# A prologue rearranged in a two-layer graph network kernel: normalisation order, root products and preparation work

**Trace summary.** The page is one execution under the profiler, slowest core; times in us unless marked ns, Lnnn a source line. Parts: engine busy times, 40 slices in busy tenths (PEclk is TensorE's granted clock), DMA queues, the critical chain, the costliest instruction groups (busy, mean ns, idle before and its releaser), DMA issues.

```text
span 2273.4 us, 44052 instructions
## 1 busy us (share of the span) xinstructions
PE 1913.4 (84%) x13887; PEld 1426.1 (63%) x13888; DVE 1636.0 (72%) x5007; ACT 925.8 (41%) x1562; POOL 1534.2 (67%) x1615
## 2 busy tenths in 40 slices
PE   1557989889989898898888888899898889779997
PEld 1445555556666566666666665677776667557776
DVE  7678878787878677676776777776776778763545
ACT  1214657565656555554544333333333233330001
POOL 4766777777777777777777777777777777772000
PEclk9668989999999898999889889899999999779997
DMA  4333655444453533344333333444544434344651
GB/s 123 90 104 91 230 169 184 134 143 130 116 165 98 155 102 99 103 106 116 93 83 91 81 91 109 108 117 120 149 122 134 138 112 111 80 150 129 248 208 48
DMA packets 175169, 283.13 MB, mean 125 GB/s; under 512 B 88999, under 2 KB 129239, under 8 KB 167306
## 3 DMA queue, kind: packets, MB, share of 16 engines
q1 hardware_dynamic: 120044, 142.47, 19.8%
q0 software_dynamic: 50016, 76.92, 15.9%
q10 hardware_dynamic: 4896, 61.02, 7.1%
HBM read 187.93 MB, written 92.34 MB: 123 GB/s over the span
## 4 chain that ended last, share of the span: by engine, by line
POOL 54%; issue 20%; PE 13%; DVE 7%; DMA 1%; POOLq 1%; DVEq 0%; ACT 0%; ACTq 0%
POOL gat L721 54%; PE apply_ps L994 3%; PE count_ps L994 2%; PE hid_ps L994 2%; PE w_ps L959 2%; PE count_ps L972 1%; PE agg_ps L981 1%; DMA gat<-node_table,idx 1%; PE agg_ps L1017 1%; DVE arena L1446 1%; PE hid_ps L950 1%; DVE h_all L1373 1%; PE count_ps L1137 1%; DVE hot L1344 1%; DVE acc L1361 0%
## 5 line engine op out<-in xcount | busy, mean ns | idle before, releaser
L721 POOL DMA_INDIRECT gat<-node_table,idx x1563 | 1505.2, 963 | 491.5 <-issue 470.9
L828 ACT ACTIVATE stage_words<-count_ps 128x490 f32 (+6 forms) x1208 | 658.8, 545 | 889.8 <-PE count_ps L972 779.7
L959 PE MATMUL w_ps<-w2t_sb,arena 97*128 97x96 f32 x3136 | 485.2, 306 | 274.1 <-DVE arena L1446 267.7
L1373 DVE TENSOR_SCALAR h_all<-iota,num_now 128x490 f16<-128x490 f16 (+6 forms) x1568 | 621.4, 396 | 68.1 <-PE count_ps L972 59.9
L959 PEld LDWEIGHTS w_ps<-w2t_sb,arena 97*128 97x128 f32 x3136 | 458.3, 220 | 337.7 <-DVE arena L1446 309.9
L972 PE MATMUL count_ps<-h_all 128*128 128x490 f16 (+6 forms) x2416 | 580.0, 347 | 18.3 <-ACT stage_words L828 11.2
L1375 DVE TENSOR_SCALAR h_all<-iota,num_now 128x256 f16<-128x256 f16 (+1 forms) x1568 | 448.9, 287 | 0.0
L1446 DVE TENSOR_TENSOR arena<-w_ps,gat 128x768 f32<-128x768 f32 x196 | 186.8, 953 | 292.0 <-DMA gat<-node_table,idx 288.0
L972 PEld LDWEIGHTS count_ps<-h_all 128*128 128x128 f16 x2416 | 225.7, 109 | 215.2 <-issue 109.8
L981 PEld LDWEIGHTS agg_ps<-hot,arena 128*96 128x96 f32 x3136 | 316.1, 175 | 21.2 <-issue 8.2
L981 PE MATMUL agg_ps<-hot,arena 128*96 128x96 f32 x3136 | 319.9, 258 | 0.0
(11 more groups left out here) (168 smaller groups left out, 1010.3 us busy)
## 6 DMA issues: line engine op xcount, KB each, us to landing
acc<-counts_dram SPq DMA_DIRECT2D x25, 1344.0 KB, 6.4
gat<-node_table,idx POOLq DMA_INDIRECT x1563
edge_parts<-arena SPq DMA_DIRECT2D x196, 108.0 KB
arena<-edge_parts SPq DMA_DIRECT2D x392, 54.0 KB
counts_dram<-stage_words ACTq DMA_DIRECT2D x5, 3136.0 KB
arena<-edge_flat SPq DMA_DIRECT2D x49, 288.0 KB
counts_dram<-stage_words ACTq DMA_DIRECT2D x5, 2240.0 KB
counts_dram<-stage_words ACTq DMA_DIRECT2D x4, 2688.0 KB
```

Source lines behind the costliest of these rows:

```text
L721: pool.indirect_dma_start(gat[s][:, j, :], None, table[0], bass.IndirectOffsetOnAxis(ap=idx[s][:, j:j + 1], axis=0)).then_inc(gat_in[s], 16)
L828: nc.scalar.activation(stages[t % 2][:, :, bass.ds(at_column + part * x.nodes, x.nodes)], count_ps[fill % BANKS][:, 0:x.keys].rearrange("p ...
L959: last = nc.tensor.matmul(w_ps[:, j, 0:D], hid[:, j * P:(j + 1) * P], w2t_sb[:, :], start=True, stop=True)
L1373: nc.vector.tensor_scalar(key_hot(v, tile, x), iota16[:, 0:x.keys].rearrange("p (q r) -> p q r", q=Q), now[:, 0, j:j + 1], None, ALU.is_equal)
```

**Starting point.**

| what | value |
|---|---|
| time, median of 3 runs | 2281.96 us (2276.87 to 2284.69) |
| the profiled execution: time, span | 2275.58 us, 2273.4 us |
| PE (TensorE matmul) busy | 1913.4 us, 84% |
| VectorE (DVE) busy | 1636.0 us, 72% |
| GpSimd (POOL) busy | 1534.2 us, 67%; of it 1505.2 us in the 1563 indirect DMAs of line 721 |
| ScalarE (ACT) busy | 925.8 us, 41% |
| mean granted TensorE clock | 0.904 of full speed |
| chain that ended last | POOL 54%, issue 20%, PE 13%, DVE 7% |

**Reference program.**

```python
h = jnp.maximum(_layernorm(x), 0.0)
hid = jax.nn.relu(edge_attr_17 @ W1.T + b1)          # per edge
msg = (hid @ W2.T + b2) * h[src]                     # gather of 200000 rows
agg = segment_sum(msg, dst, num_segments=6250)
x = x + jax.nn.relu(h @ Ws.T + bs + agg @ Wn.T + bn) # h @ Ws.T + ...: the "root" part
h = jnp.maximum(_layernorm(x), 0.0)
out = segment_sum(h[src] @ W + b, dst); deg = clip(segment_sum(1, dst), 1)
return x + out / deg[:, None]
```

**Modification.** The node bounds move behind the normalisation on VectorE, and the load of `x` moves ahead of the load of `dst_flat` in SyncE's queue. In the normalisation VectorE keeps only the reciprocal; ScalarE does the ReLU and the scaling, one activation of 128x96 for each tile. Of the split of the first edge block and of W1 the last step moves from GpSimd to VectorE, and the earlier ones move up between the turns. The clearing of the accumulators is cut into 8 parts between GpSimd's squares. The root products leave the prologue: in each of slots 0 to 6 one block is transposed (in two halves, straight from `h_sb`), in slots 1 to 7 it is multiplied and copied, and it is stored block by block. VectorE's preparation is cut into pieces over slots 0 to 13. LAG goes from 8 to 12, PACE from 164 to 152, and a node update that would meet a merge is moved by up to 8 slots. Lines cut from the diff are marked with "...".

```diff
-LAG = 8
-PACE = 164
+LAG = 12
+PACE = 152
...
-UPDATE = dict(FINAL)
+MERGES = {close + 3 for close in CLOSE}
+UPDATE = {k: next(u for u in range(g, g + 9) if u not in MERGES and u + 1 not in MERGES) for k, g in FINAL.items()}
...
-            sp.dma_start(dst_b, dst_flat.rearrange("(p q e) -> p q e", p=BP, e=GE)).then_inc(dstb_in, 16)
-            sp.wait_ge(x_zeroed, 1)
             sp.dma_start(w1b_sb, w1b).then_inc(w1_in, 16)
             for turn in range(BLOCKS):
                 t0, t1 = turn * Q, min((turn + 1) * Q, TILES - 1)
+                if turn == BLOCKS - 1:
+                    sp.wait_ge(x_zeroed, 1)
                 sp.dma_start(x_sb[:, t0:t1, :], nodes(x[t0 * P:t1 * P, :])).then_inc(x_in[turn], 16)
             sp.dma_start(x_sb[0:LAST, TILES - 1, :], x[(TILES - 1) * P:N, :]).then_inc(x_in[BLOCKS - 1], 16)
+            sp.dma_start(edge_rows, edge_flat[0, :, :]).then_inc(edge_in, 16)
+            sp.dma_start(dst_b, dst_flat.rearrange("(p q e) -> p q e", p=BP, e=GE)).then_inc(dstb_in, 16)
             sp.dma_start(dst_i, dst_ids.rearrange("p (g j) -> p g j", j=J)).then_inc(dst_in, 16)
-            sp.dma_start(edge_rows, edge_flat[0, :, :]).then_inc(edge_in, 16)
...
+            for it in range(BLOCKS):
+                sp.wait_ge(normal_done, it + 1)
+                if it == 5:
+                    sp.wait_ge(w1_ready, 1)
+                    sp.dma_start(w1_parts, w1_split[:, :, :]).then_inc(w1_out, 16)
+                    store_edges(0)
+                    load_edges(1)
+                sp.dma_start(nodes(table[0][it * Q * P:(it + 1) * Q * P, :]), h_sb[:, it * Q:(it + 1) * Q, 0:D]).then_inc(table_out, 16)
...
+            def store_root(k):
+                sp.wait_ge(node_used, k + 1)
+                sp.dma_start(block(root_dram, k), block(stage_words[1], k)).then_inc(root_out, 16)
...
+            def bounds():
+                sp.wait_ge(bounds_ready, 1)
+                sp.dma_start(bounds_dram.rearrange("c (p q) -> p c q", p=BP), bnd[:, :, :]).then_inc(bounds_out, 16)
+                sp.wait_ge(bounds_out, 16)
+                sp.dma_start(ends[:, :], bounds_dram[1:2, :]).then_inc(bounds_in, 16)
+                sp.dma_start(mores, bounds_dram[2:3, :]).then_inc(bounds_in, 16)
+                sp.dma_start(base_i, bounds_dram[1:2, :].to_broadcast([P, GROUPS])).then_inc(base_in, 16)
+
+                sp.dma_start(units_dram.rearrange("c (p q) -> p c q", p=BP), bnd_units[:, :, :]).then_inc(units_out, 16)
+
+                sp.wait_ge(units_out, 16)
+                sp.wait_ge(centered, BLOCKS)
+                sp.dma_start(unit_bounds.rearrange("a (c n) -> a c n", c=2), units_dram.rearrange("(a c) n -> a c n", a=1)).then_inc(units_in, 16)
...
+                if S < g <= S + BLOCKS:
+                    store_root(g - S - 1)
                 first_ids(g)
+                if g == 1:
+                    bounds()
                 if g == S - 1:
                     store_edges(1)
                     load_edges(2)
                     sp.wait_ge(dst_used, 1)
                     sp.dma_start(src_i, src_cols.rearrange("p (g j) -> p g j", j=J)).then_inc(src_in, 16)
                     sp.dma_start(unit_i, units_dram[1:2, :].to_broadcast([P, UNITS])).then_inc(unit_in, 16)
-                if g == 2 * S - 1:
-                    sp.wait_ge(node_used, BLOCKS + 1)
-                    sp.dma_start(root_dram, root.rearrange("p t d -> p (t d)")).then_inc(root_out, 16)
+                if g == 2 * S:
                     sp.wait_ge(place_ready, 1)
                     sp.dma_start(place_dram, unit_t.bitcast(I32)).then_inc(place_out, 16)
                     sp.wait_ge(place_out, 16)
+                    sp.wait_ge(trans_done, 2 * BLOCKS - 4)
                     sp.dma_start(place_b, place_dram.to_broadcast([P, UNITS])).then_inc(place_in, 16)
                     sp.dma_start(place_i, place_dram).then_inc(place_row, 16)
-                    sp.wait_ge(root_out, 16)
...
-            for n in range(2):
-                pool.memset(acc_rows[n], 0.0).then_inc(acc_ready, 1)
-            pool.memset(gat[0], 0.0).then_inc(acc_ready, 1)
-            pool.memset(xb[:, :, :], 0.0).then_inc(acc_ready, 1)
             pool.iota(iota16[:, :], [[1, HALF]], base=0, channel_multiplier=0,
                       allow_small_or_imprecise_dtypes=True).then_inc(pool_consts, 1)
             pool.iota(column1[:, :], [[P, CHUNKS]], base=1, channel_multiplier=1,
                       allow_small_or_imprecise_dtypes=True).then_inc(pool_consts, 1)
 
+            pool.memset(gat[0], 0.0).then_inc(acc_ready, 1)
+            pool.memset(xb[:, :, :], 0.0).then_inc(acc_ready, 1)
+
+            def clear_part(n):
+
+                rows, part = acc_rows[n % 2], (W + NPAD + W) // 4
+                width = rows.shape[1]
+                pool.memset(rows[:, n // 2 * part:width if n // 2 == 3 else (n // 2 + 1) * part], 0.0).then_inc(acc_ready, 1)
+
             for it in range(BLOCKS):
                 rows = h_sb[:, it * Q:(it + 1) * Q, 0:D]
                 pool.wait_ge(centered, it + 1)
                 pool.tensor_tensor(xc[:, it * Q:(it + 1) * Q, :], rows, rows, ALU.mult).then_inc(squared, 1)
-            pool.wait_ge(w1_step, 1)
-            pool.tensor_tensor(w1b_sb, w1b_sb, w1_split[:, 0, :], ALU.subtract).then_inc(w1_step, 1)
-            pool.wait_ge(edge_part1, 1)
-            pool.tensor_tensor(edge_rows, edge_rows, edge_split[:, 0, :], ALU.subtract).then_inc(edge_rest, 1)
-            pool.wait_ge(w1_step, 3)
-            pool.tensor_tensor(w1_split[:, 2, :], w1b_sb, w1_split[:, 1, :], ALU.subtract).then_inc(w1_ready, 1)
-            pool.wait_ge(edge_part2, 1)
-            pool.tensor_tensor(edge_split[:, 2, :], edge_rows, edge_split[:, 1, :], ALU.subtract).then_inc(edge_part3, 1)
+                clear_part(it)
+                if it == 2:
+                    pool.wait_ge(w1_step, 1)
+                    pool.tensor_tensor(w1b_sb, w1b_sb, w1_split[:, 0, :], ALU.subtract).then_inc(w1_step, 1)
+                    pool.wait_ge(edge_part1, 1)
+                    pool.tensor_tensor(edge_rows, edge_rows, edge_split[:, 0, :], ALU.subtract).then_inc(edge_rest, 1)
+            clear_part(BLOCKS)
             for x in SECTIONS:
                 pool.iota(unit_k[:, x.unit_slice], [[0, x.turns], [-1, x.units]], base=x.units - 1, channel_multiplier=0,
                           allow_small_or_imprecise_dtypes=True).then_inc(unit_consts, 1)
-                pool.memset(unit_win[:, x.unit_slice], float(x.window)).then_inc(unit_consts, 1)
-            pool.wait_ge(acc_ready, 4)
+            pool.wait_ge(acc_ready, 10)
...
-            edge_first(0)
+
+            def normal_of(it):
+
+                act.wait_ge(dve_norm, it + 1)
+                for tile in range(it * Q, (it + 1) * Q):
+                    last = nc.scalar.activation(h_sb[:, tile, 0:D], h_sb[:, tile, 0:D], ACT.Relu, scale=stat[:, 3, tile:tile + 1])
+                last.then_inc(normal_done, 1)
+
             for turn in range(BLOCKS):
                 root_of(turn + 1, slice(turn * Q, (turn + 1) * Q))
-
-            def stage_of(it):
-                act.wait_ge(normal_done, it + 1)
-                act.wait_ge(trans_done, it + 1)
-                nc.scalar.activation(stage, h_sb[:, it * Q:(it + 1) * Q, :], ACT.Copy).then_inc(stage_done, 1)
-
-            def transpose_of(it, u):
-                act.wait_ge(trans_done, it + 2)
-                act.wait_ge(node_done, it + 1)
-                nc.scalar.activation(at, trans_ps[u][0:D1, 0:Q, :], ACT.Copy).then_inc(copied, 1)
-
-            stage_of(0)
-            for it in range(BLOCKS):
-                if it + 1 < BLOCKS:
-                    stage_of(it + 1)
-                transpose_of(it, it % 2)
-                if it == 3:
+                if turn > 0:
+                    normal_of(turn - 1)
+                if turn == 1:
+                    edge_first(0)
+                if turn == 4:
                     act.wait_ge(w1_step, 2)
                     nc.scalar.activation(w1_split[:, 1, :], w1b_sb, ACT.Copy).then_inc(w1_step, 1)
                     edge_second(0)
+            normal_of(BLOCKS - 1)
+
+            def transpose_of(it, m):
+
+                act.wait_ge(trans_done, 2 * it + m + 1)
+                if m == 0 and it > 0:
+                    act.wait_ge(node_done, it)
+                nc.scalar.activation(at[:, m * MID:Q if m else MID, :], trans_ps[0:D1, 0:Q - MID if m else MID, :], ACT.Copy).then_inc(copied, 1)
...
+                if g < BLOCKS:
+                    transpose_of(g, 0)
                 if g + 2 < GROUPS:
                     relu(g + 2)
+                if g < BLOCKS:
+                    transpose_of(g, 1)
...
+            def transposes(it, m):
+
+                pe.wait_ge(normal_done, it + 1)
+                if it + m > 0:
+                    pe.wait_ge(copied, 2 * it + m)
+                for q in range(m * MID, Q if m else MID):
```

(156 more changed lines are left out.)

20 lines of the change are left out of this document (9 added, 11 removed).

**Effect.** New time over old: 0.9849, so faster.

| what | before | after |
|---|---|---|
| median | 2279.41 us (2276.56 to 2284.69) | 2243.74 us (2242.74 to 2246.43) |
| ratio of the two, 95% interval | | 0.9849 (0.9833 to 0.9866) |
| span of the profiled execution | 2273.4 us | 2241.2 us |

What follows compares the result with a forecast made beforehand. The prediction took GpSimd's gathers to bound the kernel, so the end moves with the first gather and the gathers' stalls. From 2282 us it took 26 us for the earlier first gather and 12 us for fewer stalls: 2244 us, range 2226 to 2264.

Steps and rivals of the forecast that it cites:

- it started from 2282 us: Start of the sum: the time of the kernel before, from which 26 and 12 us were subtracted.
- The gathers bound the kernel and the end follows the first one: In the slots: GpSimd's 1563 gathers set the pace, so the end moves with the first gather and the gathers' stalls.
- 1975 us for all gathers: GpSimd's chain: 1563 gathers of 0.945 us at the median, 0.3 us of issue ahead of each, need some 1975 us.
- four buffers give 40 us behind the first gather: First slots: first message ready near 52 us, while four buffers keep GpSimd at work from about 40 until 80 us.
- The first gather 26 us earlier, at 40 us: Prologue: the first gather moves from 66.60 us to about 40 us, which takes 26 us off the end.
- the turns of the normalisation end at about 34 us: VectorE's prologue: turns start near 6 us with x's first block, each loses the 0.86 us scaling, ending about 34 us.
- 6 us to the landing and ScalarE together: Prologue: ScalarE's last block and the table's landing fill the stretch from turns' end, about 34 us, to first gather, about 40.
- Fewer waits, worth 12 us: Gathers up to 260 us: preparation in pieces of 4 to 8 us saves about 12 of 16.9 us waiting for indices.
- kept 5 us of waits: Early slots: of 16.9 us of index waits only about 12 go, since root work now also loads these slots.
- The tail and the moved counting at zero: End of the kernel: the tail keeps its jobs and the moved counts are given zero.
- The way to a slower end: First 13 slots take 14 us, not 10, spending the lead; denser counting from slot 164 slows TensorE: 2295 us; slower 0.04.

**Why the prediction came out right in its sum, and where its steps missed.**

The prediction was 2244 us and the kernel took 2243.74 us, but two of its terms were wrong in opposite directions: 26 us for the earlier first gather, where 13.4 us were measured, and 12 us for fewer waits in the gathers, where 18.8 us were. Besides, it started from 2282 us, where the kernel before took 2279.41 us. With the two measured terms its sum would be 2250 us; that it met the time within 1 us is luck. The forecast gain of 38 us stands against 34 us by the ratio of the runs.

Some words for what follows. VectorE's message of a group is its product of edge weights and gathered rows, and frees the buffer of the group for the gathers four groups later. The lag is the time from the end of a group's last gather to the start of its message. A lump is one of five blocks of VectorE's preparation of the count matrix, which stood in slots 0, 1, 2, 5 and 6; the change cuts them into pieces over slots 0 to 13.

**The main cause.** GpSimd's chain of 1563 gathers, 0.944 us each at the median with 0.3 us of issue between them, sets the end. The change starts it earlier and takes nearly all waits out of it. From the first gather to the last took 1995.5 us before and 1977.5 us after, with waits of 20.6 and 1.8 us; the first gather moved from 66.6 to 53.2 us; the rest behind the last gather stayed, 211.3 and 210.5 us. Two runs show the parts by themselves. With only the first gather held back to 65.4 us the changed kernel took 2260.28 us, 14 us more. With only the preparation in pieces, the counting four slots later and the moved node updates, the kernel before took 2258.31 us against 2280.24 us, 22 us less. The two make 36 us, each good to 4 or 5 us, and the change gave 34 us, with an interval of 31 to 38 us. Undone together in the changed kernel the two do not add up: with the first gather held and the preparation in lumps again it took 2258.74 us, no more than with the gather held alone. The lag then rose to 27.7 us at most.

**The gathers bound the kernel and the end follows the first one: right.** The run that held the first gather shows it: that gather came 12.2 us later, the last 15.0 us later and the median 14 us later. It is shown for a later start only: with the clearings moved the first gather came 7.25 us earlier, but the gathers took 8.6 us more in its profile and the time stayed, 2244.38 us. The prediction's 1975 us for all gathers do not follow from its terms, a median of 0.945 us and 0.3 us of issue, which give some 1950 us; the measured 1977.5 us hold gathers of 0.961 us in the mean. Nor do four buffers give 40 us behind the first gather, but 35 us (53.17 to 88.08 us), as the first group has three gathers only. Neither changes the sum.

**The first gather 26 us earlier, at 40 us: wrong, it came at 53.2 us.** The prediction let the turns of the normalisation end at about 34 us, since each loses a scaling of 0.86 us and they start 10 us earlier. Its own rows give 31 us: 31.2 us of turns less seven scalings, from 6 us on. The turns start at 4.71 us, a little ahead of the 6 us assumed, but end at 42.54 us. The step that failed is the length of a turn: it took the rows of the kernel before, in which GpSimd did only squares beside the turns, and missed that the change puts a clearing of 1.44 us behind each square. A small VectorE operation that comes during the square then lasts until the clearing behind the square ends: a TENSOR_SCALAR of 7 elements a row took 2.00 us behind a square and one clearing and 3.46 us behind a square and two, where the same operation took 0.62 us beside a square alone and 0.17 us with nothing of GpSimd beside it. With the clearings moved out of the turns the last reciprocal ended at 35.73 us and the first gather came at 45.92 us, so 7 of the missing 13 us are theirs.

The trace of the kernel before already shows such a hold, ahead of its turns:

```profile
7.04 5.57 POOL L692 MEMSET acc<- 128x6560 f32 x1
...
11.10 2.82 DVE L1196 TENSOR_SCALAR bnd_units<-bnd_units 98x8 int32<-98x8 int32 x1
...
12.55 0.74 POOL L693 MEMSET gat<- 128x768 f32 x1
...
13.23 0.66 POOL L694 MEMSET xb<- 128x672 f32 x1
...
16.78 1.31 POOL L703 TENSOR_TENSOR stage_words<-h_all 128x672 f32<-128x672 f32 x1 [2.27 <-DVE h_all L1160]
...
17.49 0.62 DVE L1158 TENSOR_SCALAR stat<-stat 128x7 f32<-128x7 f32 x1
```

The first TENSOR_SCALAR, on 8 elements a row, comes while GpSimd clears an accumulator (until 12.61 us). It ends at 13.92 us, 0.03 us behind the last of the two clearings that follow. The changed kernel does it in 0.17 us at 47.05 us. The second TENSOR_SCALAR comes during a square and ends 0.02 us behind it. So what clearings between the turns would cost stood in this trace.

By the Trainium skill, "SBUF — State Buffer", section "SBUF: two separate sides", VectorE and GpSimd share a pair of ports under an exclusive lock, for VectorE where it runs in a two-port mode or has two inputs in SBUF beside a GpSimd operation that reads SBUF, and the one that comes second stands still until the other's instruction ends. The trace agrees on the standing still: the ends lie 0.03 us apart (13.16 and 13.13 us; 40.11 and 40.08 us). No run here shows whether this TENSOR_SCALAR runs in a two-port mode. By the same section the one that starts first gets the ports; here VectorE's operation starts at 11.16 us and GpSimd's clearing at 11.69 us, and the clearing went first.

In the run with the clearings moved, three of them stand ahead of the first turn and still hold it, 2.17 us where the operation takes 0.17 us. Without this the turns would by estimate have ended at about 34 us, where the prediction had them; so the clearings are by estimate all of the 8.5 us by which the turns end late. Nearly 5 us more lie behind the last reciprocal, where the prediction gave 6 us to the landing and ScalarE together and the trace shows 10.6 us (42.54 to 53.17 us): ScalarE's last fourteen activations end at 46.02 us, SyncE has the store of the edge parts and the next load of edges in its queue ahead of the last two table stores (44.53 to 46.81 us), issues these from 46.85 us, and the first gather starts 5.3 us behind the end of that issue.

**Fewer waits, worth 12 us: right in kind, too small.** The prediction kept 5 us of waits, because the transposes, products and copies of the root were to load the same slots. They did not matter: the message of a group, which before started 36.0 us behind the end of its gathers at group 3 and 35.4 us at group 7, is never more than 10.1 us behind in the first 17 groups of the changed kernel. The long waits arise only when this lag nears the 30 us that four buffers give; the least lag with one was 27.7 us. The prediction priced the waits by how much preparation stood in a slot and not by whether the lag reached this limit. The limit shows in the runs. With the preparation in lumps again the changed kernel was only 6 us slower, with its first lumps costing 7.3 us in two waits, and the lumps in slots 8 and 9, with over 16 us from message to message, costing none, as they started from a lag of 6.0 us. And the kernel before, with its lumps kept and only the second pair moved from slots 5 and 6 to slots 8 and 9 and the counting with them, took 2266.27 us, 14 us less than before: three slots more without a lump took the lag from 23.9 to 4.7 us before the next one came. How much of the gain is the later counting that comes with the moved lumps no run separates.

**The tail and the moved counting at zero: right within what was measured.** GpSimd keeps its pace with six units in a slot (38.12 us busy of 50 from 1900 us on), and last gather to end differs by 0.8 us. All six experiments have the moved counting too, and there that stretch was 205.1 to 209.9 us, in one profile each. So it varies by some 5 us with the counting where the change put it, and what the counting itself adds or saves there no run isolates.

**The way to a slower end did not come about.** It wanted the first 13 slots to take 14 us each, so that the lead of the buffers is spent, and TensorE to fall behind later. The first messages came 9, 12 and 10 us apart, and the longest step, 15.2 us across the second clearing of a stage, started from a lag of 4.9 us; and GpSimd kept its pace late in the kernel, as above.

**What to carry to other kernels.**

Where one engine's queue paces everything and works some buffers ahead, follow the lag of its consumer from slot to slot: in these runs work beside it was free until the lag neared the depth of the buffers, and cost from there, so both cutting a lump and moving it behind some light slots remove the waits. When a GpSimd operation moves beside VectorE's small operations, price these by how long that operation lasts, with all that GpSimd has ready directly behind it, and not by their own rows. A sum that comes out right is no proof of its terms: cut the span at the first and last instruction of the pacing queue and check each stretch.

**What the runs showed of the hardware that was not expected.**

- A VectorE operation on 128x7 elements that came during a GpSimd square (1.31 us) was held to the end of the square, 0.62 us in all. With one clearing of 1.44 us directly behind the square it was held through this too (2.00 us), and with two through both (3.46 us): GpSimd's next operation was served ahead of the one of VectorE that already stood waiting.
- The mean length of the same 1563 gathers was 961 ns in the changed kernel, 963 ns before and with the first gather held, and 964 to 967 ns in the five others, with medians of 944 to 947 ns. Some of these kernels differ only in their prologue. Over 1563 gathers that is up to 9 us, more than the 7 us by which moving the clearings advanced the first gather. It lies in a small part of the gathers: in the changed kernel 1396 last up to 950 ns, with the clearings moved 1372. Each kernel has one profile, so whether it is the kernel or the single execution, and what sets it, stays open.
